# Cross-attention maxima in four 512-column places, with part of the next layer's products moved into the attention blocks

## What was changed

The maxima are taken in 13 tiles of at most 512 columns for each head tile, 104 for a block, in a ring of four places of 512 columns; the turned shift and the late products take their turn in the same ring. The shift is negated, turned and copied in two halves of four head tiles, the first copied by ScalarE after chunk 28, the second by VectorE; the first items of the next block's maxima go ahead of the border. The weighing lags by two chunks where it lagged by one. The low part of the queries is formed by a TensorE product with a negated diagonal and a copy by ScalarE, where VectorE did it. Block 0's maxima read a copy of the queries, made by GpSimd, whose upper 64 rows are zero, against all 128 rows of the keys. The 51 small value products of this attention leave the scan stage and become five jobs of the first stage. Of the 27 dense products for layer 1, four stay there, and 23 are issued inside the blocks, after chunks 12 and 38.

```diff
+    k.minus_low = k.sb("minus_low", [P, P], F32R)
+            nc.vector.tensor_scalar(k.minus_low[:], k.ident[:], k.half_sel_q[:], None, ALU.mult)
...
-    def values(self, pe, w_kv, chunks):
-
-        nc, k = self.k.nc, self.k
-        for c in chunks:
-            n = P if c < NCH - 1 else TAIL
-            if c in (0, self.CUT):
-                pe.wait_ge(self.ctx_loaded[1 if c else 0], 16)
-            ins = nc.tensor.matmul(self.v_ps[0:n, c, :], k.ctx_T[:, c * P:c * P + n], w_kv[:, HD:2 * HD], start=True,
-                                   stop=True)
-        if NCH - 1 in chunks:
-            ins.then_inc(self.v_ready, 1)
...
-    def take_values(self, dve):
-        nc, k, full = self.k.nc, self.k, NCH - 1
-        dve.wait_ge(self.v_ready, 1)
-        nc.vector.tensor_copy(k.val_ones[:, 0:full, 0:HD], self.v_ps[:, 0:full, :])
-        nc.vector.tensor_copy(k.val_ones[0:TAIL, full, 0:HD], self.v_ps[0:TAIL, full, :]).then_inc(self.v_taken, 1)
...
-    WIDE = 2 * HALF
-    RANGES = [(c0, min(WIDE, CTX - c0)) for c0 in range(0, CTX, WIDE)]
+    RANGES = [(c0, min(HALF, CTX - c0)) for c0 in range(0, CTX, HALF)]
     NR = len(RANGES)
-    UNITS = HB * NR
+    TILES = HB * NR
+    PLACES = 4
+    LAG = 2
     ctx = ExitStack()
...
+            val0_jobs = [(c, min(13, NCH - 1 - c)) for c in range(0, NCH - 1, 13)] + [(NCH - 1, 1)]
+            key_jobs = [(c0, min(HALF, CTX - c0)) for c0 in range(0, CTX, HALF)]
+            val_jobs = [(c, min(4, NCH - 1 - c)) for c in range(0, NCH - 1, 4)] + [(NCH - 1, 1)]
+            VAL0, KEYS = len(val0_jobs), len(key_jobs)
+            NJOBS = VAL0 + KEYS + len(val_jobs)
+            EARLY_JOBS = VAL0 + 4
+            HELD = 4
+            late_jobs = list(range(EARLY_JOBS, NJOBS))
+            TURN_AT, LAST_AT, FIRST_TURN = 28, 48, 66
+            FEW = 3
+            first = [(0, u) for u in range(FIRST_TURN + 1)] + [(0, "A")] + [(0, u) for u in range(FIRST_TURN + 1, TILES)]
+            def border(b):
+                return [(b + 1, 0), (b, "B"), (b + 1, 1), (b + 1, 2)] if b + 1 < NB else [(b, "B")]
+            items_at = []
+            job_at = {}
+            for b in range(NB):
+                todo = list(range(FEW, TILES)) if b + 1 < NB else []
+                count = len(todo)
+                for c in range(NCH):
+                    now = ([], [])
+                    if todo and c < LAST_AT:
+                        for j in range(2):
+                            n = (count * (2 * c + j + 1)) // (2 * LAST_AT) - (count * (2 * c + j)) // (2 * LAST_AT)
+                            now[j].extend((b + 1, u) for u in todo[:n])
+                            del todo[:n]
+                        if c == TURN_AT:
+                            now[1].append((b + 1, "A"))
+                    if late_jobs and c in (12, 38):
+                        job_at[b * NCH + c] = late_jobs[0]
+                        now[1].append(("job", late_jobs.pop(0)))
+                    if c == NCH - 1 and b + 1 < NB:
+                        now[1].extend(border(b + 1))
+                    items_at.append(now)
+            order = first + border(0) + [x for now in items_at for half in now for x in half]
+            place = {x: i for i, x in enumerate(order)}
             def rows(blk):
                 lo = HALF_P * (blk % 2)
                 return slice(lo, lo + HALF_P)
-            def max_half(pe, blk, u, a):
-                h, r = u // NR, u % NR
-                c0, cols = RANGES[r]
-                n = min(HALF, cols - a)
-                if a == 0 and not (blk == 0 and u < 2):
-                    pe.wait_ge(unit_used, blk * UNITS + u - 1)
-                if n <= 0:
+            def bank(item):
+                return max_ps[:, place[item] % PLACES, :]
+            def free_place(pe, item):
+                if place[item] < PLACES:
                     return
-                ins = nc.tensor.matmul(max_ps[:, u % 2, a:a + n], q_stack[rows(blk), blk // 2, h * P:(h + 1) * P],
-                                       k.key_stack[rows(blk), c0 + a:c0 + a + n], start=True, stop=True)
-                if a + n == cols:
-                    ins.then_inc(unit_ready, 1)
-            def max_unit(pe, blk, u):
-                for a in (0, HALF):
-                    max_half(pe, blk, u, a)
-            def turn_shift(pe, blk):
-                pe.wait_ge(parts_ready, blk + 1)
-                for h in range(HB):
-                    ins = nc.tensor.transpose(shift_ps[0:2, h * P:(h + 1) * P], part2[:, h, :].bitcast(F32), k.ident[:])
+                blk, what = order[place[item] - PLACES]
+                if blk == "job":
+                    pe.wait_ge(job_copied, what + 1)
+                elif what in shift_ready:
+                    pe.wait_ge(shift_ready[what], blk + 1)
+                else:
+                    pe.wait_ge(tile_used, blk * TILES + what + 1)
+            def max_tile(pe, blk, u):
+                h, (c0, n) = u // NR, RANGES[u % NR]
+                if blk == 0:
+                    queries, keys = q_first[:, h * P:(h + 1) * P], k.key_stack[:, c0:c0 + n]
+                else:
+                    queries, keys = q_stack[rows(blk), blk // 2, h * P:(h + 1) * P], k.key_stack[rows(blk), c0:c0 + n]
+                nc.tensor.matmul(bank((blk, u))[:, 0:n], queries, keys, start=True, stop=True).then_inc(tile_ready, 1)
+
+            def turn_shift(pe, blk, half):
+
+                first_head = 0 if half == "A" else 4
+                pe.wait_ge(parts_ready, 2 * blk + (1 if half == "A" else 2))
+                for h in range(4):
+                    ins = nc.tensor.transpose(bank((blk, half))[0:2, h * P:(h + 1) * P],
+                                              part2[:, blk % 2, first_head + h, :].bitcast(F32), k.ident[:])
                 ins.then_inc(shift_turned, 1)
 
+            def issue(pe, item):
+                free_place(pe, item)
+                if item[0] == "job":
+                    layer1_job(pe, item[1], bank(item))
+                elif item[1] in shift_ready:
+                    turn_shift(pe, *item)
+                else:
+                    max_tile(pe, *item)
+            def take_shift(eng, copy, blk, half):
+                eng.wait_ge(shift_turned, 2 * blk + (1 if half == "A" else 2))
+                lo = HALF_P * (blk % 2) + TERMS
+                cols = slice(0, HALF) if half == "A" else slice(HALF, BLK)
+                copy(q_stack[lo:lo + 2, blk // 2, cols], bank((blk, half))[0:2, :]).then_inc(shift_ready[half], 1)
...
-            def halve_queries(dve, i):
-                dve.wait_ge(q_high, i + 1)
-                nc.vector.scalar_tensor_tensor(out=q_rows(i), in0=q_rows(i).bitcast(F32), scalar=k.half_sel_q[0:SPAN2, :],
-                                               in1=q_bank(i).rearrange("p (t c) -> p t c", t=4), op0=ALU.mult,
-                                               op1=ALU.add).then_inc(q_done, 1)
+            def subtract_high(pe, i):
+
+                pe.wait_ge(q_high, i + 1)
+                nc.tensor.matmul(q_bank(i), k.minus_low[:], q_rows(i), start=False, stop=True,
+                                 skip_group_check=True).then_inc(q_minus, 1)
+
+            def copy_queries(act, i, ready, done):
+                act.wait_ge(ready, i + 1)
+                nc.scalar.copy(q_rows(i), q_bank(i).rearrange("p (t c) -> p t c", t=4)).then_inc(done, 1)
...
+            EARLY = 3
+            MADE_AT = {0: 3, 4: 4, 8: 5, 12: 6, 16: 7, **{21 + 10 * i: HB + i for i in range(HB)}}
+            MINUS_AT = {1: 2, 3: 3, 7: 4, 11: 5, 15: 6, 19: 7, **{23 + 10 * i: HB + i for i in range(HB)}}
+            FIRST_JOB = 20
...
-            def attend(pe, blk, with_max):
-                pe.wait_ge(q_ready, blk + 1)
-                u = 0
+            def attend(pe, blk):
                 for c in range(NCH):
                     for j in range(JOBS):
                         e = c * JOBS + j
+                        if c == 0:
+                            pe.wait_ge(shift_ready["AB"[j]], blk + 1)
                         if not (blk == 0 and e < 3):
                             pe.wait_ge(exp_done, blk * EXPS + e - 2)
                         nc.tensor.matmul(score_ps[:, e % 3, :], k.key_stack[rows(blk), c * P:(c + 1) * P],
                                          q_stack[rows(blk), blk // 2, j * HALF:(j + 1) * HALF], start=True,
                                          stop=True).then_inc(score_ready, 1)
-                    if with_max and c <= LAST:
-                        max_unit(pe, blk + 1, u)
-                        u += 1
-                    if c >= 1:
-                        weigh(pe, blk, c - 1)
-                    elif blk > 0:
-                        weigh(pe, blk - 1, NCH - 1)
-                    if with_max and c in after_weighing:
-                        max_unit(pe, blk + 1, u)
-                        u += 1
-                    if with_max and c == NCH - 2:
-                        turn_shift(pe, blk + 1)
```

(165 more changed lines are left out.)

48 lines of the change are left out of this document (16 added, 32 removed).

## The program it belongs to

```python
# layer 0 cross-attention, 16 heads of 8, one shared key and value head
kvp = ctx @ w_kv                          # 6404 x 16
k, v = kvp[:, :8], kvp[:, 8:]
qh = (q @ w_q).reshape(1024, 16, 8)
attn_score = einsum('ihd,jd->hij', qh, k) / sqrt(8)
out = softmax(attn_score, axis=-1) @ v    # then @ w_concat, + x, layer norm
# layer 1 cross-attention, what of it needs only the context
kp = ctx @ Wk.T                           # 6404 x 128
vp = ctx @ Wv.T + bv
```

## Baseline

| | |
|---|---|
| median of 3 executions | 2249.99 us (2240.22 to 2252.94) |
| profiled execution | 2255.29 us, span 2253.6 us, mean granted clock 0.952 |
| TensorE matmul busy | 2100.2 us, 93% |
| VectorE busy | 1590.2 us, 71% |
| ScalarE busy | 1319.3 us, 59% |
| maxima of this attention (VectorE) | 958.1 us busy, 110.1 us idle before them |
| exponentials (ScalarE) | 885.3 us busy, 237.9 us idle before them |
| 400 to 800 us: TensorE, VectorE, ScalarE | 394.69, 348.58, 313.72 us busy of 400 |

### Its profile

One profiled execution on the slowest core, in us unless ns is written; L12 is line 12 of the kernel. 1 busy time (PEld: TensorE's weight loads), 2 busy tenths in 40 slices (PEclk: granted clock), 3 DMA queues, 4 the chain that ended last, 5 costly groups with the idle time before them and its releaser, 6 DMA issues. The chain is left out here.

```text
span 2253.6 us, 38636 instructions
## 1 busy us (share of the span) xinstructions
PE 2100.2 (93%) x15240; PEld 995.6 (44%) x15240; DVE 1590.2 (71%) x2158; ACT 1319.3 (59%) x2189; POOL 120.0 (5%) x156
## 2 busy tenths in 40 slices
PE   8777999999999999999999999899589997999898
PEld 5223343333333333333333333477533333777755
DVE  4997578898888988889888882223778873444335
ACT  4232157777777777777777778533247773333421
POOL 1560000000000000000000000000200010000000
PEclk7898599999999999999999999899779999999989
DMA  4110000000000000000000000011000000000011
GB/s 135 56 65 0 0 1 1 1 1 1 1 1 1 1 1 1 1 1 1 1 1 1 1 1 1 13 33 35 1 1 1 0 0 0 1 1 0 1 33 33
DMA packets 22978, 24.59 MB, mean 11 GB/s; under 512 B 5728, under 2 KB 20224, under 8 KB 22576
## 3 DMA queue, kind: packets, MB, share of 16 engines
q1 hardware_dynamic: 21648, 20.44, 3.0%
q10 hardware_dynamic: 1184, 2.10, 0.2%
HBM read 21.81 MB, written 0.59 MB: 10 GB/s over the span
## 5 line engine op out<-in xcount | busy, mean ns | idle before, releaser
L959 DVE TENSOR_REDUCE sb_max_partial<-ps_max_ps 128x1 f32<-128x1024 f32 (+1 forms) x896 | 958.1, 1107 | 110.1 <-PE ps_max_ps L802 104.4
L950 ACT ACTIVATE sb_probs<-ps_score_ps 128x512 f32<-128x512 f32 (+1 forms) x1632 | 885.3, 595 | 237.9 <-PE ps_score_ps L922 195.2
L802 PE MATMUL ps_max_ps<-sb_key_stack,sb_q_stack 64*128 64x512 f32 (+1 forms) x1664 | 608.5, 443 | 21.7 <-DVE sb_max_partial L959 9.1
L922 PE MATMUL ps_score_ps<-sb_q_stack,sb_key_stack 64*128 64x512 f32 x1632 | 592.5, 442 | 1.9 <-issue 0.4
L903 PE MATMUL ps_acc_ps<-sb_probs,sb_val_ones 128*32 128x256 f32 x6528 | 521.4, 391 | 0.9 <-ACT sb_probs L950 0.4
L922 PEld LDWEIGHTS ps_score_ps<-sb_q_stack,sb_key_stack 64*128 64x128 f32 x1632 | 241.0, 185 | 281.1 <-ACT sb_probs L950 266.3
L802 PEld LDWEIGHTS ps_max_ps<-sb_key_stack,sb_q_stack 64*128 64x128 f32 x1664 | 256.9, 188 | 159.1 <-DVE sb_max_partial L959 135.3
L903 PEld LDWEIGHTS ps_acc_ps<-sb_probs,sb_val_ones 128*32 128x32 f32 x6528 | 128.4, 108 | 293.0 <-ACT sb_probs L950 218.6
L1654 DVE TENSOR_REDUCE sb_s_max_partial<-ps_s_max_ps 128x1 f32<-128x512 f32 x256 | 170.2, 690 | 42.5 <-PE ps_s_max_ps L1579 35.7
L1644 ACT ACTIVATE sb_s_probs<-ps_s_score_ps 128x1024 f32<-128x1024 f32 x128 | 131.0, 1024 | 49.0 <-PE ps_s_score_ps L1616 46.6
L1871 DVE TENSOR_SCALAR_CACHE_REDUCE sb_x_scores<-ps_x_score_ps 128x1024 f32<-128x1024 f32 (+1 forms) x56 | 62.1, 1111 | 80.7 <-PE ps_x_score_ps L1812 80.7
(11 more groups left out here) (279 smaller groups left out, 1738.7 us busy)
## 6 DMA issues: line engine op xcount, KB each, us to landing
sb_val<-c_rows SPq DMA_DIRECT2D x16, 512.0 KB, 3.7
sb_e_w<-L_ffn_rW SPq DMA_DIRECT2D x30, 128.0 KB, 2.0
sb_e_w<-L_ffn_W_T SPq DMA_DIRECT2D x24, 128.0 KB, 2.1
sb_ctx_T<-ctx_T SPq DMA_DIRECT2D x1, 1664.0 KB, 7.8
sb_ctx_T<-ctx_T ACTq DMA_DIRECT2D x1, 1538.0 KB, 8.7
sb_x_T<-x_T SPq DMA_DIRECT2D x1, 512.0 KB, 4.0
sb_x_tok<-x ACTq DMA_DIRECT2D x1, 512.0 KB, 11.0
sb_e_w<-L_ffn_sW SPq DMA_DIRECT2D x4, 128.0 KB, 3.7
```

What stands on the lines that cost most here:

```text
L802: ins = nc.tensor.matmul(max_ps[:, u % 2, a:a + n], q_stack[rows(blk), blk // 2, h * P:(h + 1) * P], k.key_stack[rows(blk), c0 + a:c0 + a ...
L922: nc.tensor.matmul(score_ps[:, e % 3, :], k.key_stack[rows(blk), c * P:(c + 1) * P], q_stack[rows(blk), blk // 2, j * HALF:(j + 1) * HALF] ...
L950: nc.scalar.activation(probs[0:n, c % 3, j * HALF:(j + 1) * HALF], score_ps[0:n, e % 3, :], ACT.Exp).then_inc(exp_done, 1)
L959: nc.vector.tensor_reduce(partial[:, h, r:r + 1], max_ps[:, u % 2, 0:RANGES[r][1]], AX.X, ALU.max).then_inc(unit_used, 1)
```

## Timing with the edit

New time over old: 0.9642, so faster.

The kernel after takes 2164.4 us (median of 4, 2164.02 to 2167.01) against 2245.1 us of before timed beside it (2237.77 to 2252.94). The ratio is 0.9642 with a 95% interval of 0.9603 to 0.9682: 81 us or 3.6% faster.

A forecast was written before the change was run, and what follows sets the result against it. VectorE was taken as the nearest limit in a block. Gains of 8 (blocks), 4 (last block), 14 (first stage) and 2 us (scan) sum to 28 us, from 2250 to 2222 us, 8 in 10 between 2196 and 2252.

The forecast's parts named there:

- The limit in a block: In the blocks with maxima: VectorE is the nearest limit; a block goes from 70.9 to 70.4 us, 8 us off.
- The price of a narrow maximum: In the blocks: 0.665 us for 512 columns, taken from the self-attention; narrow tiles eat 7 of VectorE's 8 us idle.
- Late weighing: In the last block, without maxima: only the wait of the weighing on the newest exponential goes, 4 us gained.
- The dense products: Inside the blocks: 23 products cost about 1 us of TensorE each, mostly hidden behind VectorE's queue, within the 70.4 us.
- The first stage: Maxima of block 0: leaving products free some 37 us of TensorE, VectorE's floor is near 69 us; 14 us gained.
- The scan stage: Before the first stage: the values that leave the scan give 2 us.
- The strongest way to the other side: In the blocks: VectorE starves in lock-step with TensorE; 72.5 us a block, 24 us more, about 2254 us.

## Looking back

### Why the prediction was right about the direction and wrong about the size

**The main cause.** The kernel took 2164.4 us where 2222 us were forecast and 2245.1 us were measured before. It gained because the maxima stand in four places of 512 columns that are filled, reduced and freed one by one, where before there were two of 1024. (A place is where TensorE leaves a maxima product until VectorE has reduced it; a chunk is 128 keys, 51 to a block.) The kernel before with an even spread of its maxima products took 2236.3 us; with the same spread and the four narrow places, and nothing else of the change, it took 2155.5 us, 81 us less, and a block fell from 70.56 to 65.35 us. With two places of 512 columns, half the memory, the kernel after took 2389.2 us. TensorE issues in order: where a maxima product must wait for a place, the score behind it waits too, or the score in front of it runs alone although the other 64 rows of the array were free for the pair. In the trace TensorE's weight loads for the maxima stood idle 87.6 us of 800 before, 80.8 us of it until VectorE had freed a buffer, and 4.9 us after. A place of 1024 columns holds two products, and is freed only when both have been made and reduced. The page "PSUM — Partial Sum Buffer" of the Trainium skill, "The four PSUM rules", says that one matmul output is at most one bank of 512 fp32 columns; no product in these traces is wider. Of the rest of the change, the dense products in the blocks lost 19 us, and everything else together gained some 11 us, none of it in the blocks (2144.9 us with the dense products out of the blocks against 2155.5 us). Whether narrow places gain as much without the even spread was not run.

**The limit in a block (wrong).** This is the step that put the forecast out of its range. I took VectorE as the nearest limit and let the narrow tiles eat 7 of its 8 us of idle time, for a block of 70.4 us against 70.9 and a gain of 8 us in all. The block fell to 67.97 us, a gain of 44 us, and with the even spread and the narrow places alone to 65.35 us. What held the blocks was the exchange of places between the two engines. My sum let the four places hide some of VectorE's idle time, and had nothing for what two wide ones cost TensorE. The price of a narrow maximum was too high as well. It came from the self-attention, 0.665 us for 512 columns, whose queue often ran dry; in a full queue 1177 of them kept VectorE busy for 718.2 us, one in 0.61 us. Two such cost 1.22 us, against 1.19 us for one of 1024 columns in the kernel before and 1.22 us in the evenly spread one (645.8/544 and 668.7/547), so the narrow tiles ate some 2 us. Each lasts 0.682 us, but in a queue the next starts before it ends. The Trainium skill, "VectorE: DVE Perf Modes", section on the TRN2 errata, gives VectorE (120 + columns) cycles at 0.96 GHz from PSUM to SBUF, an estimate of 0.66 us for 512 and 1.19 us for 1024 columns. The durations agree (0.682 and 1.22 us); the distance between starts is shorter, and it is what a full queue costs.

**The floor I did not see.** A chunk lasts 1.23 us on TensorE with or without maxima, 63 us for a block. Before, 8 us of a block stood above it, most in the chunks with two units of maxima, about eight in a block, which took 1.98 us on average. Spreading the maxima evenly removed those chunks and gained almost nothing (70.56 us a block). About seven chunks in each block then took 1.49 to 1.63 us with a broken pair, and eight with three maxima products took 1.72 us. With the narrow places none of the chunks with two products took 1.49 us or more, and those with three took 1.36 us. I had not looked at TensorE by the chunk, since its busy share is near 99% either way.

**Late weighing (wrong).** I gave it 4 us in the last block. That block went from 63.9 to 63.6 us, and with the weighing back to one chunk behind the kernel took 2161.8 us. TensorE was busy throughout the last block even before (59.95 us of 60, from 1370 us on), so there was no wait on the exponential to hide.

**The dense products (wrong).** I called them about 1 us each and mostly hidden behind VectorE's queue. With all of them in the first stage the kernel took 2144.9 us, 19 us less: in the blocks they cost 1.92 us in each of the 15 blocks, 29 us, because a chunk with one takes 2.52 us in place of 1.23. Moving the 23 products out of the first stage brought the first exponential forward by only 5 us, though I had counted 37 us of TensorE for them.

**The first stage (right in direction, size not settled).** I counted 14 us. In the profiled pair it was 27.9 us, but the kernel before with only its blocks touched showed 96.1 us and not 104.9 us, so some 9 us of that is a difference between executions; against the 96.1 us it is 19 us. I had read the stage as largely at half clock. The granted clock was 0.50, the lower of the two levels (1.2 GHz), in 40 of its 105 us, between 240 and 280 us; the kernel after showed 0.83 between 240 and 260 us, and the kernel before with only its blocks touched 1.00. In the kernel before with the spread and the narrow places the stage took 90.3 us, too close to 96.1 us to tell from that difference. How the gain divides between the query products on TensorE, the copy of block 0's queries padded to 128 rows and the granted clock was not taken apart and stays open.

**The scan stage (wrong).** I gave 2 us for the small value products of this attention that leave it. They delay the first maximum by 11.5 us, but with them put back the first stage was 11.4 us shorter and the kernel took 2165.6 us. The net is nothing.

**The strongest way to the other side** was that VectorE and TensorE fall into lock-step over the places, and a block grows to 72.5 us. The mechanism is real, but I had it on the wrong kernel: the two wide buffers suffered from it, two narrow ones showed it at 81.35 us a block, and four places avoid it.

### What to carry to other kernels

Between an in-order producer and its consumer, try first to cut the same memory into more places that are freed one by one: 2048 columns as four places and not two were worth 81 us of 2236 here, with the products spread evenly. Read a stage's floor from the distance between repeats of one instruction (here 1.23 us a chunk), and price filler work by how much it lengthens that distance: a product that needs the whole array costs all of its time there, even beside an engine that looks like the limit. And price a form from a stretch in which its queue is full.

### What the runs showed of the hardware that was not expected

- Maxima of 512 columns from PSUM last 0.682 us each, but take 0.61 us each when queued. Those of 1024 columns last 1.22 us and, where they were queued in the kernel before, started 1.13 to 1.14 us apart (405.63, 406.77, 407.90, 409.03 us). Splitting 1024 columns in two cost VectorE under 0.1 us.
- Two TensorE products in different 64-row halves take the time of one, 0.34 us from pair to pair, but only if neither waits: with two places the partner came 0.31 us later and the chunk took 1.64 us.
- The same code ahead of the first block took 15.4 us less in one execution than in another (first exponential at 291.9 against 307.3 us), 8.8 us of it in the first stage. The granted clock was 0.85 against 0.77 in the first 90 us and 1.00 against 0.50 between 240 and 260 us. That the clock made the difference was not tested.
